# Reordering the correlation stage: statistics a step earlier, correlation rows a step later, three value products across a stage barrier

**Profile.** How to read it: one execution, slowest core, us unless ns; L and a number is a source line. 1 busy time by engine, 2 the same in 40 slices (tenths; PEclk the granted TensorE clock), 3 DMA queues, 4 the chain that set the end, 5 groups by cost and what they waited for, 6 DMA issues and landing times. The chain is left out here.

```text
span 1265.0 us, 24324 instructions
## 1 busy us (share of the span) xinstructions
PE 1094.9 (87%) x5989; PEld 751.6 (59%) x5990; DVE 772.6 (61%) x1895; ACT 446.6 (35%) x884; POOL 747.9 (59%) x970
## 2 busy tenths in 40 slices
PE   5889758999999998589999999998339999999995
PEld 4666545666666665346665666564226777777773
DVE  2887437888888888277888887874232232232321
ACT  1555211222222222245656565545012233332231
POOL 1555236666666666266568887877625656656552
PEclk8999978999999999789999999999559999999997
DMA  5576241110101100326665666562014444343332
GB/s 185 188 223 202 88 110 42 28 30 20 33 17 33 53 13 1 92 64 153 177 155 148 159 173 149 140 167 64 21 22 61 69 65 64 62 63 63 61 61 30
DMA packets 107913, 112.16 MB, mean 89 GB/s; under 512 B 27223, under 2 KB 94808, under 8 KB 107592
## 3 DMA queue, kind: packets, MB, share of 16 engines
q1 hardware_dynamic: 83856, 82.98, 24.7%
q0 software_dynamic: 18752, 19.84, 9.9%
q10 hardware_dynamic: 5248, 8.65, 2.4%
HBM read 74.49 MB, written 36.54 MB: 88 GB/s over the span
## 5 line engine op out<-in xcount | busy, mean ns | idle before, releaser
L1517 DVE TENSOR_REDUCE c_negmax<-c_ps_s 128x2 f32<-128x512 f32 x256 | 164.4, 682 | 51.2 <-PE c_ps_s L1744 50.8
L2068 PE MATMUL e_ps_h<-w,e_xT 128*128 x568 | 182.3, 464 | 1.5 <-ACT e_xT L1966 1.5
L1484 ACT ACTIVATE c_probs<-c_ps_t 128x1024 f32<-128x1024 f32 x128 | 131.1, 1024 | 101.1 <-PE c_ps_t L1756 100.1
L1053 PE MATMUL f_ps_h<-guT,b_qT 128*128 128x352 f32 x512 | 162.3, 471 | 3.8 <-ACT b_qT L903 3.7
L1943 POOL DMA_INDIRECT out_dram<-e_y,e_row x71 | 112.3, 1581 | 67.1 <-DVE e_y L2009 35.1
L2068 PEld LDWEIGHTS e_ps_h<-w,e_xT 128*128 128x128 f32 x568 | 103.2, 192 | 48.7 <-issue 3.9
L1769 PE MATMUL c_ps_o<-c_probs,c_va 128*32 128x256 f32 x1024 | 122.9, 387 | 10.2 <-POOL c_probs L1328 10.0
L1053 PEld LDWEIGHTS f_ps_h<-guT,b_qT 128*128 128x128 f32 x512 | 97.0, 194 | 57.8 <-issue 8.9
L1937 POOL DMA_INDIRECT e_x<-x3n,e_idx x71 | 69.7, 982 | 84.0 <-DVE e_idx L2015 77.1
L1064 PE MATMUL f_ps_d<-dnT,f_hqT 128*128 128x256 f32 (+1 forms) x384 | 97.3, 396 | 19.6 <-DVE x L983 16.6
L1742 PE MATMUL c_ps_s<-c_kst,c_qst 96*128 96x256 bf16 x512 | 97.3, 281 | 15.3 <-DMA r_w<-L_ffn_router_weight_dram 10.9
(11 more groups left out here) (301 smaller groups left out, 2081.7 us busy)
## 6 DMA issues: line engine op xcount, KB each, us to landing
k_parts<-a_kp SPq DMA_DIRECT2D x16, 384.0 KB, 3.6
c_kst<-k_parts SPq DMA_DIRECT2D x32, 192.0 KB
q_parts<-c_qp SPq DMA_DIRECT2D x16, 384.0 KB, 8.2
c_qst<-q_parts SPq DMA_DIRECT2D x32, 192.0 KB
w<-in_L_ffn_w_dram ACTq DMA_DIRECT2D x8, 704.0 KB, 5.2
c_qst<-in_x_dram SPq DMA_DIRECT2D x16, 256.0 KB, 2.8
x<-in_ctx_turned_dram SPq DMA_DIRECT2D x16, 256.0 KB, 3.1
c_qst<-in_ctx_heads_dram SPq DMA_DIRECT2D x16, 256.0 KB, 2.9
```

Of the source, the lines that this page charges most:

```text
L1053: a = nc.tensor.matmul(ps_h[:, q, 0:HALF], qT[:, p, t, c], k.guT[:, c, q * HALF:(q + 1) * HALF], start=(c == 0), stop=(c == CH - 1))
L1484: nc.scalar.activation(probs[:, g % 4], ps_t[:].rearrange("p h (t s) -> p h t s", t=TT), ACT.Exp).then_inc(exp_done, 1)
L1517: nc.vector.tensor_reduce(negmax[:, h], ps_s[:, j].rearrange("p (t s) -> p t s", t=TT), X, ALU.max, negate=True).then_inc(max_done, 1)
L2068: m = nc.tensor.matmul(ps_h[:, p, q, 0:EF], xT[:, p, c], w1[:, bass.ds(off + (c * 2 * EF + q * EF), EF)], start=(c == 0), stop=(c == CH - 1))
```

**Old kernel.**

| What | Value |
|---|---|
| time of the profiled execution | 1267.1 us |
| its span | 1265.0 us |
| granted TensorE clock, mean | 0.947 |
| TensorE busy | 1094.9 us (87%) |
| VectorE busy | 772.6 us (61%) |
| GpSimd busy | 747.9 us (59%) |
| ScalarE busy | 446.6 us (35%) |

**Task.**

```python
q = layernorm(x) @ Wq.T + bq ; k = ctx @ Wk.T + bk ; v = ctx @ Wv.T + bv
corr = irfft(rfft(q) * conj(rfft(k)))            # circular correlation over the 256 positions
mean_value = corr.mean over heads and channels    # 16 x 256
index = top_k(mean over the batch of mean_value, 5)
x = x + (sum of v rolled by index, weighted by softmax(mean_value[:, index])) @ Wo.T + bo
...
x = x + fp4 feed-forward(layernorm(x))            # its weights are quantized in blocks of 16
x = x + window attention(layernorm(x), ctx, ctx)
x = x + mixture of experts(layernorm(x))
```

**Modification.** Statistics of a batch (`variance`) are taken three batches ahead in place of two, and `std_of` and `shift_of` move to an earlier place in the ScalarE and VectorE steps. The correlation product of a batch (`rows_of`), its copy (`rows_out`), its store (`store_out`), its skewed load and its row sum are each done one step later; `g` gets a second buffer. On ScalarE the normalisation now comes ahead of `key_middle`. The value product of an odd batch moves with `rows_of`. The value products of batches 0, 2 and 4 move from the beginning of `stage_lags` to the end of `stage_correlate`, into PSUM tiles that are free there. The loop's last four steps instead of two are unrolled. In the tail of the SyncE stream the stores and skewed loads of the last batches follow each other as the diff shows.

```diff
--- before.py
+++ after.py
@@ -29,6 +29,7 @@
 HALF = FF // 2
 FCH = -(-FF // P)
 BLK = 16
+EARLY_VALUES = 3
 TOP_LAGS = 5
 HEADS, HD = 16, 16
 WINDOW = 128
@@ -251,7 +252,7 @@
         rstd, shift = (sb("a_" + n, [P, 2, TT]) for n in ("rstd", "shift"))
         xn = sb("a_xn", [P, 2, TT, D])
         xnT = sb("a_xnT", [P, 2, CH, S])
-        g = sb("a_g", [P, CH, S])
+        g = sb("a_g", [P, 2, CH, S])
         y = sb("a_y", [P, 2, S + P])
         ckres = sb("a_ckres", [P, 2, TT, S])
         kp = sb("a_kp", [P, 2, 3, TT, S], BF16)
@@ -282,11 +283,11 @@
 
             for n in range(4):
                 step(n // 2, n % 2, n)
-            with eng.Fori(0, B // 2 - 3) as i:
+            with eng.Fori(0, B // 2 - 4) as i:
                 for p in range(2):
                     step(i + 2, p, i * 2 + 4 + p)
-            for p in range(2):
-                step(B // 2 - 1, p, B - 2 + p)
+            for n in range(B - 4, B):
+                step(n // 2, n % 2, n)
 
         ahead = lambda n, d: not isinstance(n, int) or n + d < B
         since = lambda n, d: not isinstance(n, int) or n >= d
@@ -335,9 +336,10 @@
                     load_keys(n, i, p)
                     if since(n, 3):
                         store_keys(n - 3, i - 2 + p, 1 - p)
-                        store_out(n - 3, i - 2 + p, 1 - p)
                     if since(n, 4):
-                        skewed(n - 4, i - 2, p)
+                        store_out(n - 4, i - 2, p)
+                    if since(n, 5):
+                        skewed(n - 5, i - 3 + p, 1 - p)
 
                 load_rows(2, 0)
                 for n in range(2, 6):
@@ -347,10 +349,11 @@
                         step(i + 3, p, i * 2 + 6 + p)
                 for p in range(2):
                     step(B // 2 - 1, p, B - 2 + p)
-                skewed(B - 4, B // 2 - 2, 0)
-                for n in range(B - 3, B):
-                    store_keys(n, n // 2, n % 2)
-                    store_out(n, n // 2, n % 2)
+                for n in range(B - 5, B):
+                    if n >= B - 3:
+                        store_keys(n, n // 2, n % 2)
+                    if n >= B - 4:
+                        store_out(n, n // 2, n % 2)
                     skewed(n, n // 2, n % 2)
                 for p in range(2):
                     sp.wait_ge(st_k[p], 16 * (B // 2))
@@ -419,15 +422,16 @@
                     nc.scalar.activation(y[:, p, S:S + P], ps_y[:, 0:P], ACT.Copy).then_inc(y_out, 1)
 
                 def step(i, p, n):
+                    if ahead(n, 2):
+                        std_of(n + 2)
                     key_high(n, i, p)
                     if ahead(n, 1):
                         transposed(n + 1, (p + 1) % 2)
                     if ahead(n, 2):
-                        std_of(n + 2)
+                        normed(n + 2, p)
                     key_middle(n, p)
-                    if ahead(n, 2):
-                        normed(n + 2, p)
-                    rows_out(n, i, p)
+                    if since(n, 1):
+                        rows_out(n - 1, i - 1 + p, 1 - p)
 
                 act.sem_inc(y_out, 1)
                 for n in range(2):
@@ -435,6 +439,7 @@
                     normed(n, n)
                 transposed(0, 0)
                 steps(act, step)
+                rows_out(B - 1, B // 2 - 1, 1)
 
             @block.vector
             def _(dve):
@@ -484,28 +489,34 @@
 
                 def step(i, p, n):
                     dve.wait_ge(g_done, n + 1)
-                    dve.wait_ge(y_done, n + 1)
+                    dve.wait_ge(y_done, n)
                     for c in range(CH):
-                        m = nc.vector.tensor_scalar(g[:, c], ps_g[:, c], k.kbias[:, c:c + 1], None, ALU.add)
+                        m = nc.vector.tensor_scalar(g[:, p, c], ps_g[:, c], k.kbias[:, c:c + 1], None, ALU.add)
                     m.then_inc(g_out, 1)
                     if ahead(n, 2):
-                        variance(i, p + 2, n + 2)
+                        shift_of(n + 2, p)
                     if p == 0:
                         scale_weights(i)
                     else:
                         stretch_weights()
-                    if ahead(n, 2):
-                        shift_of(n + 2, p)
-                    if p == 1:
-                        dve.wait_ge(v_done, i + 1)
-                        k.projected(n, ps_v[:]).then_inc(v_out, 1)
+                    if p == 0 and since(n, 2):
+                        dve.wait_ge(v_done, i)
+                        k.projected(n - 1, ps_v[:]).then_inc(v_out, 1)
+                    if ahead(n, 3):
+                        variance(i, p + 3, n + 3)
 
                 dve.sem_inc(g_out, 1)
                 for n in range(2):
                     variance(0, n, n)
                     shift_of(n, n)
+                variance(0, 2, 2)
                 dve.wait_ge(k.ffn_loaded, 16 * 5)
                 steps(dve, step)
+                dve.wait_ge(v_done, B // 2)
+                k.projected(B - 1, ps_v[:]).then_inc(v_out, 1)
+                for m in range(EARLY_VALUES):
+                    dve.wait_ge(v_done, B // 2 + 1 + m)
+                    k.projected(2 * m, (ps_g, ps_x, ps_v)[m][:]).then_inc(v_out, 1)
                 dve.drain()
 
             @block.tensor
@@ -518,6 +529,22 @@
                         for t in range(TT):
                             m = nc.tensor.transpose(ps_x[:, c, t * P:(t + 1) * P], xn[:, p % 2, t, c * P:(c + 1) * P], k.ident[:])
                     m.then_inc(xT_done, 1)
+
+                def rows_of(n):
+
+                    i, p = divmod(n, 2)
+                    pe.wait_ge(ld_c[p], i * 16 + 16)
+                    pe.wait_ge(g_out, n + 2)
+                    pe.wait_ge(y_out, n + 1)
+                    for a in range(TT):
+                        for c in range(CH):
+                            turned = k.xr[:, n * TT + c].rearrange("p (a s) -> p a s", a=TT)
+                            m = nc.tensor.matmul(ps_y[:, 0:S], g[:, p, c, a * P:(a + 1) * P], turned[:, :, ::-1] if a == 0 else turned[:, ::-1, ::-1],
+                                                 start=(a == 0 and c == 0), stop=(a == TT - 1 and c == CH - 1))
+                    m.then_inc(y_done, 1)
+                    if p == 1:
+                        after(pe, v_out, i)
+                        k.project(pe, n, ps_v).then_inc(v_done, 1)
 
                 def step(i, p, n):
 
@@ -528,23 +555,12 @@
                             m = nc.tensor.matmul(ps_g[:, m_], k.qk[:, c, m_ * P:(m_ + 1) * P], xnT[:, p, c],
                                                  start=(c == 0), stop=(c == CH - 1))
                     m.then_inc(g_done, 1)
-                    if since(n, 4):
-                        k.sum_rows(pe, n - 4, i - 2, p)
                     if ahead(n, 1):
                         transposes(i, p + 1, n + 1)
-
-                    pe.wait_ge(ld_c[p], i * 16 + 16)
-                    pe.wait_ge(g_out, n + 2)
-                    pe.wait_ge(y_out, n + 1)
-                    for a in range(TT):
-                        for c in range(CH):
-                            turned = k.xr[:, n * TT + c].rearrange("p (a s) -> p a s", a=TT)
-                            m = nc.tensor.matmul(ps_y[:, 0:S], g[:, c, a * P:(a + 1) * P], turned[:, :, ::-1] if a == 0 else turned[:, ::-1, ::-1],
-                                                 start=(a == 0 and c == 0), stop=(a == TT - 1 and c == CH - 1))
-                    m.then_inc(y_done, 1)
-                    if p == 1:
-                        after(pe, v_out, i)
-                        k.project(pe, n, ps_v).then_inc(v_done, 1)
+                    if since(n, 1):
+                        rows_of(n - 1)
+                    if since(n, 5):
+                        k.sum_rows(pe, n - 5, (n - 5) // 2, 1 - p)
 
                 pe.sem_inc(y_done, 1)
                 for c in range(CH):
@@ -552,6 +568,12 @@
                 transposes(0, 0, 0)
                 for n in range(B):
                     step(n // 2, n % 2, n)
+                rows_of(B - 1)
+                k.sum_rows(pe, B - 5, (B - 5) // 2, 1)
+                for m, ps in enumerate((ps_g, ps_x, ps_v)[:EARLY_VALUES]):
+                    if ps is ps_v:
+                        pe.wait_ge(v_out, B // 2)
+                    k.project(pe, 2 * m, ps).then_inc(v_done, 1)
 
 
 def stage_lags(nc, k, x, mix_rows):
@@ -615,11 +637,9 @@
                         m.then_inc(w_turned, 1)
 
                 def project(m):
-                    after(pe, v_out, m - 1)
+                    after(pe, v_out, m - EARLY_VALUES - 1)
                     k.project(pe, 2 * m, ps_v[:, m % 2]).then_inc(v_done, 1)
 
-                for m in range(3):
-                    project(m)
                 for c in range(CH):
                     nc.tensor.matmul(ps_m[:, 0:S], k.xsum[:, c], k.qlag_wide[:, c], start=False, stop=False, skip_group_check=True)
                 for b in range(B - 4, B):
@@ -660,11 +680,9 @@
```

(4 more changed lines are left out.)

**Outcome.** Slower: a run takes 0.68% more time than it did.

The changed kernel takes 1275.83 us (median of 9 runs, 1272.96 to 1282.6) beside 1268.52 us of the kernel before in the same runs; the ratio is 1.0068 with a 95% interval of [1.0043, 1.0094]. It is slower, by 0.4 to 0.9%.

The account below looks back on a forecast made before the run. TensorE was taken as nearly full in the correlation stage, with the loop of key store, high part and remainder limiting its pairs. Gains of 2 + 4 = 6 us, counted as 5, gave 1262 us, range 1255 to 1269.

Parts of the forecast that it names:

- The key loop: Correlation stage: key store, ScalarE's high part, GpSimd's remainder, 6.4 to 6.55 us a turn; pairs about 13.0 us, gain 2 us.
- the way to the other side: Correlation loop: later GpSimd settling adds 1 us a pair, longer tail eats barrier's gain; about 1274 us; chance of slower 0.08.
- The barrier comes 3 us later, the products in front of it save 7 us, so 4 us are left: End of correlation stage: value products moved ahead save 7.0 us, SyncE's longer tail costs about 3 us, leaving 4 us.
- SyncE's string of stores: SyncE's tail: last rows a step later, skewed loads waiting for their stores ahead of key stores; barrier about 3 us later.
- The 1 us that the sum set off for instructions side by side: Whole sum: of 6 us gained only 5 were counted, since instructions that come to lie side by side may stretch.
- The three value products fill idle time in front of the barrier: Stage barrier: TensorE idles 4.61 us there; three value products, 7.0 us behind it, would fill idle time if moved ahead.

**Why the prediction was wrong.**

Forecast were 1262 us, a gain of 5 us; measured were 1275.83 us against 1268.52 us, slower by 0.68%, outside the range. The main cause of the outcome is the end of the correlation stage: with the last key stores and the last rows of the changed kernel put in another order there, and nothing else changed, it took 1268.0 us, as long as the kernel before (ratio 1.0004 [0.9978, 1.003]), and its first lag product behind the barrier came 6.0 us earlier than in the changed kernel. A second cause lies in the length of ScalarE's program: the kernel before with two more unrolled ScalarE steps and no other change took 1270.82 us, ratio 1.0031 [1.0012, 1.0050]. The changed kernel with two ScalarE steps less unrolled took 1274.51 us, ratio 1.0055 [1.0037, 1.0073], so this is the smaller part.

- *The key loop holds the stage's pace, so the reordered product gains little.* The mechanism was right: with the key store put ahead of the key load in SyncE's stream the high part of the keys no longer waited for the DMA in the loop, and the changed kernel fell to 1268.33 us. The size was off: forecast were pairs of 13.0 us and a gain of 2 us in all. Pairs took 13.39 us before and 13.61 us after, so the high part of batch 14 came 1.4 us later. The diff leaves the loop's links where they are. The same exchange gained in the kernel before too (1262.32 us, ratio 0.9956 [0.9937, 0.9975]), so the loop does not explain why the changed kernel is the slower one.
- *Each pair might grow because the middle key part now comes behind the normalisation and GpSimd's weight settling is pushed back* (the way to the other side). It was not what made this kernel slower, since its pairs barely changed (0.2 us each, while pairs in one and the same order differ by that much and more between executions: 13.28 to 13.61 us). But that chain is there: with the key loop opened a pair stopped at 13.06 us, on weights settled, statistics taken behind them and ScalarE's step waiting for these.
- *The barrier comes 3 us later, the products in front of it save 7 us, so 4 us are left.* This is the step that failed, in sign: the lag product came 3.9 us later (148.52 against 144.58 us), of which 2.5 us arose behind the high part of batch 14. In place of a gain of 4 us, nothing or a loss came: from that high part to the lag product it took 20.8 us before and 23.3 us after, and 20.8 us in another execution with the same order at the end. I had counted SyncE's string of stores alone. The key store of batch 13 in it also holds up the last high part, and behind that stood, in ScalarE's order, the copy of rows that TensorE needed: 4.37 us of waiting, then eight products in 3.75 us at the lower clock. With the end put in order the wait fell to 0.20 us, the lag product came at 142.49 us, 18.3 us behind that high part. The 1 us that the sum set off for instructions side by side has no row behind it, and no run shows it.
- *The three value products fill idle time in front of the barrier.* Wrong here. TensorE was late, not idle; with them back behind the barrier the kernel took 1271.44 us (ratio 1.0018 [0.9994, 1.0043], which touches that of the changed kernel, 1.0068 [1.0043, 1.0094]), and TensorE's gap at the barrier was 0.74 us in place of the 4.61 us of the kernel before. No gain from them shows; that they are a loss is not shown either.
- *Left out altogether:* code behind the stage. The change unrolls two more steps at each loop's end, and in the attention stage ScalarE then sat 4.81 us at a transfer issue that took 0.44 us before, with an instruction transfer beside it. That is 3.0 us between two copies of its output, of which 2.1 us come back by the last copy.

What stays open: up to the last gate activation of the feed-forward 3.4 us more were lost in this profile. In its rows sixteen gate products take 6.69 us at a granted 0.75 where the kernel before shows 5.00 us at 1.00, so 1.7 us of it fell to the clock, but no run isolates what put it there; over the kernels with that same code this stretch took 333.8 to 337.3 us, and with the shorter ScalarE program 337.0 us although those products took 5.00 us. The new order of the end was not tried in the kernel before, where the key store of batch 13 also left behind skewed loads; how much of the 7.8 us lay open there too is not known. Nor was it tried to combine the ordered end with the shorter program.

**What to carry to other kernels.**

When work is put off by a step, follow the last items through every in-order stream to the barrier: a step late in the loop can be free, while at the end the late item stands behind other waits of its stream. Before one loop of waits is shortened, take the time of one turn of the others; here an exchange of two calls in SyncE's stream, with no reordering of the arithmetic, gave 0.44% where the reordering gave none. And count instructions as well as work: an unrolled step can cost in code far away from it.

**What the runs showed of the hardware.**

A longer program slowed an engine some 430 us behind the place where it was longer. In the four changed-order kernels with four ScalarE steps unrolled at the loop's end the same issue of a weight load took 4.36 to 4.84 us, in the kernel before with four steps 4.28 us, and in the three kernels with two steps, in either order, 0.44 us; each long one had an instruction transfer on the queue q14 beside it. The Trainium skill, Runtime: NRT & Kernel Launch, section Instruction fetch mechanics, says that each engine's instruction memory is refilled in blocks of 16 KiB over a DMA queue of its own, and that the cost of crossing a block's boundary is mostly hidden. The refilling agrees with the instruction transfers in the trace (one on q8 and one on q14 beside the issue, 0.02 and 0.01 MB). If the held issue is such a crossing, which is inferred, its cost was not hidden at this place: about 4 us.

The clock is the second. The last correlation product took 3.75 us at a granted 0.50 behind a wait of 4.37 us, and 1.97 us behind one of 0.20 us with the end put in order. A late operand thus cost about 1.8 us more than its wait, but not each time: behind a wait of 2.88 us, in the changed kernel with the shorter ScalarE program, the same product took 1.97 us at a granted 1.00.
